# Three of eight tiles of y transposed by VectorE and DMAs instead of TensorE in a fused quantised-attention and feed-forward kernel

**Profile.** How to read it: one execution, slowest core, us unless ns; L and a number is a source line. 1 busy time by engine, 2 the same in 40 slices (tenths; PEclk the granted TensorE clock), 3 DMA queues, 4 the chain that set the end, 5 groups by cost and what they waited for, 6 DMA issues and landing times.

```text
span 113.0 us, 1710 instructions
## 1 busy us (share of the span) xinstructions
PE 103.0 (91%) x634; PEld 57.2 (51%) x638; DVE 81.1 (72%) x131; ACT 51.2 (45%) x48; POOL 59.6 (53%) x72
## 2 busy tenths in 40 slices
PE   2995587899899999999999999999999999999980
PEld 2994453334355546446446444454464554643660
DVE  0639778358988799794444309898989999999320
ACT  4005895897580753999998100037443030030000
POOL 3233767930884124988999990222059999200000
PEclk9999999999999999999999999999999999999999
DMA  3789999999999999300031342100000130040441
GB/s 92 224 326 423 417 407 410 407 413 404 412 412 404 413 410 400 155 7 3 35 151 64 128 186 115 71 0 0 0 3 0 72 119 0 0 186 0 186 145 49
DMA packets 6489, 21.62 MB, mean 191 GB/s; under 512 B 848, under 2 KB 1104, under 8 KB 6480
## 3 DMA queue, kind: packets, MB, share of 16 engines
q1 hardware_dynamic: 6336, 21.50, 48.4%
q10 hardware_dynamic: 144, 0.00, 0.1%
HBM read 17.31 MB, written 4.19 MB: 190 GB/s over the span
## 4 chain that ended last, share of the span: by engine, by line
PE 71%; DMA 8%; ACT 6%; DVE 5%; POOL 3%; issue 3%; SPq 2%; DVEq 0%
PE spare_bank L734 24%; PE ffn_bank L734 18%; DMA y<-x 8%; PE yT_bank L708 5%; PE att_bank L717 5%; PE ffn_bank L779 5%; PE spare_bank L717 3%; ACT ctx_u L386 3%; PE ffn_bank L717 3%; PE yT_bank L717 3%; ACT x_u L391 2%; PE yT_bank L779 2%; PE att_bank L708 2%; DVE x_stats L467 1%; DVE y L506 1%
## 5 line engine op out<-in xcount | busy, mean ns | idle before, releaser
L316 POOL TENSOR_TENSOR y<-y,bias_g 128x1024 f32<-128x1024 f32 x8 | 21.6, 2720 | 0.0
L386 ACT ACTIVATE ctx_u<-ctx_raw,par,inv 128x1024 uint8<-128x1024 f32 x15 | 18.1, 1229 | 5.6 <-DMA ctx_raw<-ctx_kv 5.6
L303 POOL TENSOR_SCALAR ctx_q<-ctx_u,nzero 128x1024 bf16<-128x1024 uint8 x15 | 16.7, 1121 | 5.4 <-ACT ctx_u L386 5.3
L407 ACT ACTIVATE norm<-y,y_beta,y_alpha 128x1024 f32<-128x1024 f32 (+1 forms) x9 | 10.2, 1145 | 17.4 <-POOL y_beta L295 17.3
L292 POOL TENSOR_TENSOR y_alpha<-y_var,neg_half 128x1 f32<-128x1 f32 x8 | 4.4, 549 | 21.9 <-DVE y_var L510 21.9
L563 DVE SCALAR_TENSOR_TENSOR w_differs<-w,w_raw 128x1024 uint8<-128x1024 f16 x8 | 14.7, 1854 | 0.0
L734 PE MATMUL spare_bank<-w,n_lo 128*128 128x512 f16 x64 | 14.6, 379 | 0.0
L734 PE MATMUL spare_bank<-w,n_hi 128*128 128x512 f16 x64 | 14.6, 379 | 0.0
L717 PE MATMUL att_bank<-ctx_q,aT 128*128 128x512 bf16 x46 | 11.6, 379 | 3.2 <-POOL ctx_q L303 3.0
L467 DVE BATCH_NORM_STATS2 x_stats<-y 128x6 f32<-128x512 f32 x16 | 10.3, 682 | 4.4 <-DMA y<-x 4.3
L516 DVE BATCH_NORM_STATS2 y_stats<-y 128x6 f32<-128x512 f32 x16 | 10.3, 685 | 1.6 <-DVE y L506 0.6
(11 more groups left out here) (78 smaller groups left out, 147.5 us busy)
## 6 DMA issues: line engine op xcount, KB each, us to landing
ctx_raw<-ctx_kv SPq DMA_DIRECT2D x16, 512.0 KB, 14.0
w_raw<-w_t SPq DMA_DIRECT2D x8, 512.0 KB, 15.4
y<-x SPq DMA_DIRECT2D x7, 512.0 KB, 15.6
out<-y SPq DMA_DIRECT2D x7, 512.0 KB, 2.6
y<-x SPq DMA_DIRECT2D x2, 256.0 KB, 3.0
bias_g<-bias SPq DMA_DIRECT2D x1, 512.0 KB, 16.3
out<-y SPq DMA_DIRECT2D x1, 256.0 KB, 2.0
out<-y SPq DMA_DIRECT2D x2, 128.0 KB, 2.0
```

The lines of the kernel that those rows point to most:

```text
L303: nc.gpsimd.tensor_scalar(ctx_q[:, k, :], ctx_u8[:, k, :], nzero2[:, :], 1.0, ALU.add, ALU.mult).then_inc(ctx_q_pool, 1)
L316: nc.gpsimd.tensor_tensor(y[:, t, :], y[:, t, :], bias_g[:, :], ALU.add).then_inc(y_bias_ready, 1)
L386: nc.scalar.activation(ctx_u8[:, k, :], ctx_raw[:, k, :], ACT.Identity, bias=zero2, scale=inv2[:, :]).then_inc(ctx_u8_ready, 1)
L407: nc.scalar.activation(norm[:, t % 2, cols], y[:, t, cols], ACT.Identity, bias=y_beta[:, t:t + 1], scale=y_alpha[:, t:t + 1]).then_inc(nor ...
```

**Old kernel.**

| what | value |
|---|---|
| time, median of 3 runs | 114.93 us (114.77 to 114.95) |
| profiled execution | 114.9 us, its span 113.0 us |
| TensorE (PE) busy | 103.0 us, 91% of the span |
| VectorE (DVE) busy | 81.1 us, 72% |
| ScalarE (ACT) busy | 51.2 us, 45% |
| GpSimd (POOL) busy | 59.6 us, 53% |
| granted TensorE clock | 1.00 |
| chain that ended last | PE 71%, DMA 8%, ACT 6%, DVE 5% |
| PE busy, 75 to 105 us | 29.85 of 30 us |
| DVE busy, 85 to 95 us and 95 to 105 us | 10.00 and 9.73 of 10 us |

**Reference program.**

```python
def fake_quant(x, scale, zp):
    q = jnp.clip(jnp.round(x / scale + zp), 0.0, 255.0)
    return (q - zp) * scale

# x: (2, 512, 1024) f32, ctx: (2, 1024, 1024) f32, weight: (1024, 1024) f32 holding fp8 values
att = jnp.matmul(fake_quant(_layernorm(x), x1_scale, x1_zp), fake_quant(ctx, x2_scale, x2_zp))
x = x + jnp.tanh(g_xattn[0]) * att
ffn = jnp.einsum('bsi,oi->bso', _layernorm(x), weight * weight_scale) + bias
x = x + jnp.tanh(g_ffn[0]) * ffn
```

**Patch.** For tiles 5, 6 and 7, TensorE no longer transposes. VectorE transposes the normalised rows in 32x32 blocks into a slot of ctx_raw, which is free by then; SyncE's queue then issues 16 DMAs for each tile, each of which moves 32 partitions x 1 KB from one group of partitions to another, in another slot of ctx_raw. ScalarE's cast and VectorE's subtraction read that slot instead of PSUM. The stores of tiles 4 to 7 are issued behind all 48 of these DMAs. check_zeros and check_w(0) to check_w(2) move ahead of attention(4) on VectorE, check_w(3) and keep_low(7) move too, and the tiles that stay on TensorE all use yT_bank.

```diff
+    BLOCK = 32
+    GROUPS = P // BLOCK
+    BY_BLOCKS = (5, 6, 7)
...
+        def blocks(t):
+            return ctx_raw[:, BY_BLOCKS.index(t), :]
+
+        def columns(t):
+            return ctx_raw[:, KH + BY_BLOCKS.index(t), :]
+
+        def by_k(rows, t):
+            return rows[:, t % SLOTS, :, :].rearrange("p k (g i) -> p k g i", g=GROUPS)
+
+        def columns_by_k(t):
+            return columns(t).rearrange("p (g k i) -> p k g i", g=GROUPS, k=KT)
...
-            for t in range(NT - 1):
+            def gather_columns(t):
+                sp.wait_ge(blocks_ready, BY_BLOCKS.index(t) + 1)
+                for a in range(GROUPS):
+                    for g in range(GROUPS):
+                        sp.dma_start(columns(t)[a * BLOCK:(a + 1) * BLOCK, g * KT * BLOCK:(g + 1) * KT * BLOCK],
+                                     blocks(t)[g * BLOCK:(g + 1) * BLOCK, a * KT * BLOCK:(a + 1) * KT * BLOCK]).then_inc(
+                                         columns_in[BY_BLOCKS.index(t)], 16)
+
+            for t in range(TPB):
+                store(t)
+            for t in BY_BLOCKS:
+                gather_columns(t)
+            for t in range(TPB, NT - 1):
                 store(t)
...
             def normalise(t):
                 act.wait_ge(y_beta_ready, t + 1)
                 if t > 1:
-                    act.wait_ge(yT_ready, NH * (t - 1))
+                    act.wait_ge(yT_ready, NH * min(t - 1, TPB + 1))
+                if t - 2 in BY_BLOCKS:
+                    act.wait_ge(blocks_ready, BY_BLOCKS.index(t - 2) + 1)
...
+                elif t in BY_BLOCKS:
+                    act.wait_ge(columns_in[BY_BLOCKS.index(t)], 16 * GROUPS * GROUPS)
+                    nc.scalar.copy(by_k(n_hi, t), columns_by_k(t)).then_inc(hi_ready, 1)
...
+            def transpose_blocks(t):
+                dve.wait_ge(norm_ready, norm_count(t))
+                nc.vector.transpose(blocks(t).rearrange("p (a k i) -> p a k i", a=GROUPS, k=KT),
+                                    norm[:, t % 2, :].rearrange("p (k a j) -> p a k j", a=GROUPS, k=KT)).then_inc(blocks_ready, 1)
...
+                elif t in BY_BLOCKS:
+                    dve.wait_ge(hi_ready, t + 2)
+                    nc.vector.tensor_tensor(by_k(n_lo, t), columns_by_k(t), by_k(n_hi, t), ALU.subtract).then_inc(lo_ready, 1)
...
             x_statistics(7)
+            check_zeros()
+            check_w(0)
             keep_low(3)
             add_ffn(2)
+            check_w(1)
             keep_xT(6)
             keep_xT(7)
+            check_w(2)
             add_ffn(3)
...
             y_statistics(6)
+            transpose_blocks(5)
             keep_low(4)
             add_attention(7)
             y_statistics(7)
-            check_zeros()
-            check_w(0)
+            transpose_blocks(6)
             keep_low(5)
-            check_w(1)
+            transpose_blocks(7)
+            check_w(3)
             add_ffn(4)
-            check_w(2)
-            check_w(3)
             keep_low(6)
             check_w(4)
+            keep_low(7)
             add_ffn(5)
             check_w(5)
             check_w(6)
-            keep_low(7)
             check_w(7)
             add_ffn(6)
             add_last_ffn(0)
...
-            def transpose_5():
-                pe.wait_ge(y_ready, 6)
-                transpose_y(5)
-
             pe.wait_ge(y_ready, 7)
-            ffn(4, transpose_5)
+            ffn(4)
             pe.wait_ge(y_ready, 8)
-            ffn(5, lambda: transpose_behind(6))
+            ffn(5)
             pe.wait_ge(out_ready, 5)
-            ffn(6, lambda: transpose_behind(7))
+            ffn(6)
             last_ffn()
```

More of the change, by code:

```diff
@@ L140, in aT_pairs @@
             return aT[:, t % SLOTS, :, :].rearrange("p (j r) m -> p j r m", r=PAIR)
-        def yT_banks(t):
-            return att_bank if t in (TPB + 1, TPB + 3) else yT_bank
+        def blocks(t):
[6 more added lines that the diff above has]
+            return columns(t).rearrange("p (g k i) -> p k g i", g=GROUPS, k=KT)
         att_banks = (att_bank, yT_bank, ffn_bank, att_bank, yT_bank, att_bank, spare_bank, ffn_bank)
@@ L178, in gated_quant_matmul_ffn_kernel @@
         hi_ready, lo_ready, y_bias_ready = sem("hi_ready"), sem("lo_ready"), sem("y_bias_ready")
+        blocks_ready = sem("blocks_ready")
+        columns_in = [sem(f"columns_in{t}") for t in BY_BLOCKS]
         ffn_done, out_ready = sem("ffn_done"), sem("out_ready")
@@ L413, in keep_high @@
                         act.wait_ge(yT_ready, h + 1)
-                        nc.scalar.copy(k_half(n_hi[:, t % SLOTS], h), yT_banks(t)[:, half(h)]).then_inc(hi_ready, 1)
+                        nc.scalar.copy(k_half(n_hi[:, t % SLOTS], h), yT_bank[:, half(h)]).then_inc(hi_ready, 1)
+                elif t in BY_BLOCKS:
+                    act.wait_ge(columns_in[BY_BLOCKS.index(t)], 16 * GROUPS * GROUPS)
+                    nc.scalar.copy(by_k(n_hi, t), columns_by_k(t)).then_inc(hi_ready, 1)
                 else:
                     act.wait_ge(yT_ready, NH * (t + 1))
-                    nc.scalar.copy(n_hi[:, t % SLOTS, :, :].rearrange("p k m -> p (k m)"), yT_banks(t)[:, :]).then_inc(hi_ready, 1)
+                    nc.scalar.copy(n_hi[:, t % SLOTS, :, :].rearrange("p k m -> p (k m)"), yT_bank[:, :]).then_inc(hi_ready, 1)
             act.wait_ge(quant_ready, 3)
@@ L526, in keep_low @@
                         dve.wait_ge(hi_ready, h + 1)
-                        nc.vector.tensor_tensor(k_half(n_lo[:, t % SLOTS], h), yT_banks(t)[:, half(h)], k_half(n_hi[:, t % SLOTS], h),
+                        nc.vector.tensor_tensor(k_half(n_lo[:, t % SLOTS], h), yT_bank[:, half(h)], k_half(n_hi[:, t % SLOTS], h),
                                                 ALU.subtract).then_inc(lo_ready, 1)
+                elif t in BY_BLOCKS:
+                    dve.wait_ge(hi_ready, t + 2)
+                    nc.vector.tensor_tensor(by_k(n_lo, t), columns_by_k(t), by_k(n_hi, t), ALU.subtract).then_inc(lo_ready, 1)
                 else:
                     dve.wait_ge(hi_ready, t + 2)
-                    nc.vector.tensor_tensor(n_lo[:, t % SLOTS, :, :].rearrange("p k m -> p (k m)"), yT_banks(t)[:, :],
+                    nc.vector.tensor_tensor(n_lo[:, t % SLOTS, :, :].rearrange("p k m -> p (k m)"), yT_bank[:, :],
                                             n_hi[:, t % SLOTS, :, :].rearrange("p k m -> p (k m)"),
@@ L702, in transpose_y @@
             def transpose_y(t):
-                bank = yT_banks(t)
+                bank = yT_bank
                 for h in range(NH):
```

**After the run.** The kernel now needs 15.1% more time.

The changed kernel takes 133.05 us (median of 4 runs, 131.51 to 133.81) against 114.85 us before (4 runs, 114.39 to 114.95). The ratio is 1.151, 95% interval 1.143 to 1.159: 15% slower. Two of the four runs of the changed kernel, the profiled one among them, were in a slower state, so the ratio is taken from the other two, 131.51 and 132.40 us, and lies a little under that of the medians. The profiled execution took 133.81 us, its span is 132.0 us.

What follows compares the result with a forecast made beforehand. TensorE bounds the kernel from 75 us; removing 2.6 us of transposes alone would give 112.3 us. The DMA detour instead starts last_ffn about 1.4 us later, the rest of the path unchanged: 116.3 us, range 112.4 to 119.0 us.

Steps and rivals of the forecast that it cites:

- a row of DMA issues in SyncE's queue that TensorE waits for: Ahead of ffn(5): TensorE, done with ffn(4) at 86.0 us, waits 3 us for tile 5, cast at 89.0 us.
- the largest term: SyncE's gather: 16 DMAs a tile one after the other, 16 x 0.38 = 6.1 us of issuing a tile.
- The time of one issue: SyncE's 48 DMAs for tiles 5 to 7: 0.34 us each, with 0.04 us between issues.
- The early weight checks fall into idle time of VectorE and cost nothing: Weight checks moved earlier on VectorE: they use its idle time, at no cost.
- The block transpose: VectorE, tile 5, from 78.54 us: costed like keep_low(4), of the same size, at 1.23 us.
- The path behind the last issue: Tile 7: issued to 98.4 us, landed near 100.2, n_lo at 102.5, add_ffn(5) 1.3 us, last_ffn at 103.8 to 104.2.
- the landing: End of each gather DMA: data has landed 2.0 us after its issue; tile 7's near 100.2 us.
- The three transposes on TensorE: Tiles 5, 6 and 7 on TensorE: 0.87 us each, 2.6 us taken out of the chain.
- the later start: Start of SyncE's row of issues, with tile 5: forecast at 79.8 us.
- The strongest way to the other side: SyncE's gather: 32-row DMAs issued in 0.2 us, tiles there in time, end at 112.4 us; chance of faster 0.28.

**Why the prediction was wrong.**

It forecast 116.3 us with a range of 112.4 to 119.0 us, and the kernel takes 133.05 us. The direction and the place of the wait, a row of DMA issues in SyncE's queue that TensorE waits for, were right; the largest term was mis-sized, one step was wrong, and one cost was left out.

- **The main cause: issuing 48 DMAs one after the other.** The time of one issue was taken from a store of the kernel before, 0.34 us, with 0.04 us between two. A copy inside SBUF was issued in 0.59 us, so the 48 take 30.8 us instead of 18.6, 12.2 us more. The kernel before had dearer issues than the store's: its first loads into SBUF were issued in 0.38 to 0.43 us. At 0.43 us the forecast would have been some 120.6 us, an estimate from these rows, so its range was too narrow even by them. With one straight copy a tile of the same bytes, 3 issues in all, the kernel takes 116.57 us instead of 133.05, and TensorE doesn't wait for tiles 5 to 7 any more. With 16 straight copies a tile over all 128 partitions the issue is 0.60 us and the time of one execution 133.30 us: 48 issues in another shape cost the same. Why an issue inside SBUF is slower than that of a store stays open. The Trainium skill, "DMA: Bandwidth & Descriptors", section "Measured (HBM→SBUF, 128 partitions, SWDGE, issued from GpSimd)", calls transfers under 64 KB dominated by their descriptors; its numbers are for loads from HBM issued by GpSimd. The trace agrees that small transfers are slow, but not on the reason: the 32 KB copies moved about 50 GB/s in a row, where the loads of the same kernel moved over 400, and the DMA engines were busy only 0.20 of that time, so the issues set the pace and not the moving.
- **"The early weight checks fall into idle time of VectorE and cost nothing" was wrong.** VectorE was idle there, but GpSimd was not: its add_bias took 3.40 us instead of 2.36 and two pairs of its casts 3.18 instead of 2.22 beside the checks, 3.0 us in all, and add_ffn(3) waits for them. With only the checks moved in the kernel before, it takes 119.26 us instead of 115.03. With only the checks put back in the changed kernel, the row of issues starts at 79.9 us instead of 83.7 (1.0 us of this is not theirs), and it takes 130.41 us, 1.5 us less than its two shortest executions (131.51 and 132.40 us). The Trainium skill, "SBUF — State Buffer", section "SBUF: two separate sides", says that a VectorE operation with two inputs in SBUF and a GpSimd operation that reads SBUF exclude each other, the one that starts first holding the ports to its end. The trace agrees: both inputs of a check lie in SBUF, two of the moved checks take 1.98 and 1.91 us beside the casts against 1.21 us alone, and with one copy a tile the subtraction of tile 5, 1.23 us from PSUM, took 3.31 us from SBUF beside add_bias; that of tile 7, when add_bias had ended, took 1.22 us from SBUF.
- **The clock was left out.** Behind its waits TensorE ran at the lower of its two levels (1.2 instead of 2.4 GHz) for a while: the granted clock was 0.69 from 96 to 101.5 us and 0.70 from 119.3 to 127 us, where it was 1.00 before. Only what stands behind the last DMA counts: the first two parts of last_ffn took 7.65 us instead of 5.36, 2.3 us. This is read from the trace; with small matmuls ahead of last_ffn its two parts still took 7.06 us, and the kernel got no faster (131.63 us at best, against 131.51). The half of ffn(5) that took 5.30 us instead of 3.62 cost nothing: with small matmuls ahead of it it took 3.63 us, and ffn(6) waited 1.7 us longer. Over the four executions of the changed kernel the time fell as the mean granted clock rose, from 133.81 us at 0.935 to 131.51 us at 0.961.
- **What was right.** The block transpose, forecast at 1.23 us, took 1.23 us. The path behind the last issue was the forecast one: landing, cast, subtraction, add_ffn(5), then last_ffn. It was forecast at 5.4 us and took 4.8 us; the 0.6 us lie in the landing, forecast at 1.8 us from the end of the last issue and measured at 1.24 us (1.83 us from its start). The three transposes on TensorE are worth 2.6 us: the span with the checks moved alone is 117.4 us, and with the block transposes and one copy a tile 114.8 us.

The sum: 116.3 us forecast, + 3.9 us for the later start (3.0 us of it from the checks, 1.0 us already there at 41 us in the profiled execution), + 12.2 us for the issues, - 0.6 us behind them, + 2.3 us for the clock make 134.1 us; the profiled execution took 133.81 us. It is the longest of the four, and no trace of the shorter ones was kept.

The strongest way to the other side was issues of 0.2 us, with every tile there in time and 112.4 us in the end. No issue that fast was seen, and the runs speak against its 112.4 us too. With only three issues the kernel takes 116.57 us, above the 115.03 us before: TensorE waits 3.03 us ahead of the transposes of tile 4, behind the GpSimd steps that the moved checks delay, and then runs attention(7) in 5.28 us instead of about 3.6. With three issues and the checks at their old place it takes 120.20 us, since TensorE waits 4.6 us for a VectorE that is delayed by its own checks and by GpSimd.

**What to carry to other kernels.**

Every DMA costs its queue an issue time, and in this case that time did not grow with the bytes (0.34 us for a store of 128 KB or 512 KB, 0.59 us for a copy of 32 KB within SBUF): multiply the number of DMAs by the issue time of the same kind of copy and compare the product with the time that the consumer leaves, before bytes or landing are looked at. Where no row of the same kind exists, let the range span the issue times of all kinds that the trace has. Work moved into idle time of one engine is free only if no other engine that works there slows beside it; look at the neighbour's chain too, and at the old place of the work, where it may have been just as dear. When a busy engine is made to wait near the end, add what its lower clock costs behind the wait, but only for waits that no later wait swallows.

**What the runs showed of the hardware.**

- A DMA from SBUF to SBUF was issued in 0.59 us (32 partitions x 1 KB), 0.60 us (128 partitions x 256 B) and 0.465 us (128 partitions x 4 KB, alone), a store from SBUF to HBM in 0.34 us. Counted from the start of the issue, 32 KB landed in 1.8 us and 512 KB in 2.9 us. A store of 512 KB was issued in 0.341 us and one of 128 KB in 0.340 us.
- The smallest operations suffer like the large ones: with one copy a tile and the checks at their old place, beside GpSimd's add_bias two VectorE operations on 128x2 elements took 2.26 us each, against 0.16 and 0.17 us in the kernel before.
- With only the checks moved, TensorE waited 3.0 us and its next 16 large matmuls took 5.30 us instead of 3.62, at a granted clock of 0.74 from 77.4 to 84 us. With 72 small matmuls in a wait of the changed kernel and 1.46 us of idle time left, the next 16 took 3.63 us at 1.00.
